# Two transformer layers on 8 cores: loads over two DMA queues, query stacks in halves, matmuls of zeros in TensorE's waits, and another order of steps

## The chip, the cores and the metric

One Trainium2 chip, all 8 cores, one program. Each core has TensorE (PE, with its weight loads PEld), VectorE (DVE), ScalarE (ACT), GpSimd (POOL), SyncE (SP) and 16 DMA engines. The metric is the device time in microseconds (us) of the slowest core. Lower is better.

## The reference, cut to what matters

Input x is 4 x 512 x 256. Two layers run one after the other, each with 16 heads of 16 dimensions, self-attention over 512 keys, cross-attention over 64 context rows, and an MLP of width 1024. Everything is float32.

```
for layer in (L0, L1):
    shift_a, scale_a, gate_a, shift_m, scale_m, gate_m = split(silu(cond) @ mod_w + mod_b, 6)
    q, k, v = split((ln(x) * (1 + scale_a) + shift_a) @ qkv_w + qkv_b, 3)
    x = x + gate_a * (softmax(q k^T / 4) v @ p_w + p_b)
    kc, vc = split(context' @ kv_w + kv_b, 2)        # context' is ln(context) in L1
    x = x + softmax((ln(x) @ q_w + q_b) kc^T / 4) vc @ c_w + c_b
    x = x + gate_m * (gelu((ln(x) * (1 + scale_m) + shift_m) @ w1 + b1) @ w2 + b2)
```

## The kernel before

Two cores share one batch element. Each core owns 256 of its 512 rows for the output, but computes layer 0 for all 512 rows, since layer 1 needs keys and values of all of them. So there are four chains: chain 0 (own 256 rows, layer 0), chain 1 (the other 256 rows, layer 0), and chains 2 and 3 (the two own tiles of 128 rows, layer 1). The cores exchange nothing.

Attention scores need more than bfloat16. Queries and keys are therefore split into three bfloat16 parts (`qpart` by GpSimd in `query_parts`, `kpart` by VectorE in `key_parts`), and the six products that matter are stacked in the contraction: `qst` and `kst` have 96 partition rows (6 terms of 16 dimensions) for each head. The stacks are written by DMAs from one place of on-chip memory to another, one for each term, on SyncE's queue. A unit of layer 0 is one of two chunks of 8 heads with all 512 columns: 6 DMAs of 128 KB in 128 rows of 1 KB for its keys and 6 for its queries. A unit of layer 1 is both chunks with 256 columns: 6 DMAs of 128 KB in 256 rows of 512 bytes each. One semaphore of `stack` stands for a unit's keys and queries together.

Attention runs in 16 groups of 4 (layer 0) or 8 (layer 1) heads: groups 0 to 3 are chain 0, 4 to 7 chain 1, 8 to 15 layer 1. For group g: `rows g j` multiplies queries by keys into the two PSUM banks R, and VectorE takes the row maxima (`maxima`). At the last of them GpSimd splits the maxima in parts (`max_parts`). `max_row g` turns them on TensorE, ScalarE copies them to `mrow`, and SyncE's queue issues a 6 KB DMA that puts them as three further rows under `qst`. Then `scores g kc` gives scores less their maximum, ScalarE takes exp into `ring`, `values g kc` multiplies by the values, `take_u` and `turn_u` bring the result out. `turn_o`, `proj`, `cross_*`, `fc1`, `fc2` are the rest of a chain. `prep 0` to `prep 6` are the products of the condition and the context: in order mod_a 0, mod_b 0, cross_kv 0, mod_a 1, context 1, mod_b 1, cross_kv 1.

One list, `STEPS`, sets the order on every engine: each engine walks through it and does its own part of each step, in order, with semaphore waits. `load` steps are SyncE's. In the kernel before all DMAs are issued by SyncE, in the order of the list.

Of the kernel before, what the change touches and what calls it, by code (L numbers as in the profile page):

```python
# [160 lines left out]
stat1 0, norm1 0, stat1 1, prep 0, norm1 1, load x 0, turn1 0, load cols 0, load const 0, load mod_a 0, load x 1,  # L161
load qk 0, load v 0, load rows 0, load mod_b 0, load ones 0, load context 0, load kv 0, turn1 1, k 0, load pqc 0,
load mod_a 1, k_parts 0, q 0, q_parts 0, prep 1, k 1, load mod_b 1, load rows 1, fold_b 0, add_p 0, add_p 1, k_parts 1,
q 1, prep 2, v 0, v 1, fold_p 0, rows 0 0, rows 0 1, rows 0 2, q_parts 1, rows 0 3, rows 1 0, max_row 0, rows 1 1,
rows 1 2, rows 1 3, scores 0 0, rows 2 0, rows 2 1, scores 0 1, rows 2 2, scores 0 2, load kv 1, load mlp 0, max_row 1,
rows 2 3, scores 0 3, load qk 1, values 0 0, load v 1, rows 3 0, values 0 1, values 0 2, prep 3, fold2 0 0, fold2 0 1,
fold2 0 2, fold2 0 3, rows 3 1, scores 1 0, values 0 3, take_u 0, rows 3 2, scores 1 1, max_row 2, rows 3 3, scores 1 2,
values 1 0, rows 4 0, scores 1 3, values 1 1, turn_u 0, load pqc 1, scores 2 0, values 1 2, values 1 3, take_u 1,
max_row 3, scores 2 1, values 2 0, prep 4, rows 4 1, scores 2 2, values 2 1, rows 4 2, turn_u 1, scores 2 3, values 2 2,
rows 4 3, scores 3 0, values 2 3, rows 5 0, take_u 2, scores 3 1, max_row 4, rows 5 1, scores 3 2, values 3 0, rows 5 2,  # L170
scores 3 3, values 3 1, turn_u 2, rows 5 3, scores 4 0, values 3 2, values 3 3, take_u 3, rows 6 0, scores 4 1,
values 4 0, max_row 5, rows 6 1, values 4 1, turn_u 3, scores 4 2, rows 6 2, turn_o 0, scores 4 3, rows 6 3, proj 0,
rows 7 0, scores 5 0, values 4 2, values 4 3, take_u 4, norm2 0, scores 5 1, max_row 6, values 5 0, rows 7 1, values 5 1,
turn2 0, scores 5 2, rows 7 2, cross_q 0, turn_u 4, rows 7 3, scores 5 3, cross_rows 0 0 0, cross_rows 0 0 1, scores 6 0,
max_row 7, cross_rows 0 1 0, cross_rows 0 1 1, values 5 2, values 5 3, cross_turn 0 0 0, scores 6 1, cross_turn 0 0 1,
# [5 lines left out]
fc1 0 6, cross_av 1, cross_norm 1 0, cross_norm 1 1, fc1 0 7, fc2 0 0, cross_proj 1, norm3 1, fc2 0 1, turn3 1, stat1 2,
fc1 1 0, fc1 1 1, fc1 1 2, fc1 1 3, norm1 2, fc1 1 4, turn1 2, k 2, k_parts 2, q 2, fc1 1 5, fc1 1 6, fc1 1 7, fc2 1 0,
fc2 1 1, rows 8 0, rows 8 1, rows 8 2, q_parts 2, rows 8 3, stat1 3, v 2, max_row 8, rows 9 0, norm1 3, rows 9 1,
load mlp 1, rows 9 2, turn1 3, scores 8 0, rows 9 3, rows 10 0, k 3, rows 10 1, rows 10 2, max_row 9, values 8 0,
rows 10 3, scores 8 1, k_parts 3, rows 11 0, v 3, scores 9 0, values 8 1, max_row 10, rows 11 1, take_u 8, scores 9 1,
rows 11 2, values 9 0, turn_u 8, rows 11 3, prep 5, rows 12 0, rows 12 1, max_row 11, scores 10 0, fold_p 1, values 9 1,
rows 12 2, fold2 1 0, take_u 9, scores 10 1, rows 12 3, values 10 0, turn_u 9, rows 13 0, scores 11 0, rows 13 1,
values 10 1, max_row 12, rows 13 2, take_u 10, scores 11 1, fold2 1 1, rows 13 3, factors 12, values 11 0, turn_u 10,
fold_b 1, rows 14 0, values 11 1, take_u 11, add_p 2, rows 14 1, max_row 13, scores 12 0, rows 14 2, rows 14 3,
scores 12 1, rows 15 0, values 12 0, turn_u 11, fold2 1 2, rows 15 1, scores 13 0, factors 13, values 12 1, add_p 3,  # L190
take_u 12, max_row 14, rows 15 2, rows 15 3, scores 13 1, values 13 0, turn_u 12, fold2 1 3, prep 6, max_row 15,
scores 14 0, values 13 1, take_u 13, scores 14 1, factors 14, factors 15, values 14 0, turn_u 13, scores 15 0,
values 14 1, take_u 14, scores 15 1, values 15 0, turn_u 14, values 15 1, take_u 15, turn_o 2, turn_u 15, proj 2,
norm2 2, turn_o 3, proj 3, turn2 2, cross_q 2, norm2 3, turn2 3, cross_rows 2 0 0, cross_q 3, cross_rows 2 0 1,
# [1121 lines left out]
```

## Time and profile before

| | |
|---|---|
| median of 3 runs | 289.4 us (285.87 to 290.8) |
| profiled execution, span of the slowest core | 288.5 us (cores: 280.3 to 288.5) |
| TensorE busy | 240.1 us, 83% |
| VectorE busy | 159.2 us, 55% |
| ScalarE busy | 107.3 us, 37% |
| GpSimd busy | 67.5 us, 23% |
| moved by DMA | 20.33 MB in 12987 packets |
| DMA sizes | w1, w2 and mod_b 1024 KB each, pqc 768, rows 640 and 256, mod_a, qk and kv 512, x and v 256, each stack term 128 |

The span is the time from the first to the last instruction of one execution on one core. The page gives no other time for that execution. A busy TensorE is not TensorE at its best: its clock has two levels, which the page gives as the share granted (1.00 is 2.4 GHz, 0.50 is 1.2 GHz), and an engine that runs at half clock shows as more busy. The stretch before 21 us has no clock record and is printed as 1.00.

### The profile page before, as it was taken

The numbers are of one execution on the slowest core, as the hardware profiler recorded it, in microseconds if no ns is written. First come the engines' busy times: TensorE is split into PE (matmuls) and PEld (weight loads), VectorE is DVE, ScalarE is ACT, GpSimd is POOL, SyncE is SP. The second block draws the span as 40 slices with busy tenths as digits, with TensorE's granted clock in tenths as the row PEclk, the third lists the DMA queues.
The fourth block names the chain that finished last, engine by engine and source line by source line (L and its number), as shares of the span: only waits on it lengthen the run. The fifth ranks groups of instructions, "written<-read, shape, count | busy, mean of one in ns | idle before, by whom it ended". The sixth has DMA issues, their size and how long they took to land.

```text
span 288.5 us, 4562 instructions; the slowest of 8 cores (280.3 to 288.5 us)
## 1 busy us (share of the span) xinstructions
PE 240.1 (83%) x1694; PEld 148.9 (52%) x1694; DVE 159.2 (55%) x325; ACT 107.3 (37%) x220; POOL 67.5 (23%) x142
## 2 busy tenths in 40 slices
...
PEclk9997985557799999999999999987979999999799
DMA  6999999921300000000000003970890000000000
GB/s 114 247 287 245 204 255 200 315 95 43 113 2 3 1 3 1 2 0 3 1 0 0 0 2 48 104 66 1 252 155 1 4 3 5 0 0 3 0 18 18
DMA packets 12987, 20.33 MB, mean 70 GB/s; under 512 B 1493, under 2 KB 10405, under 8 KB 12197
## 3 DMA queue, kind: packets, MB, share of 16 engines
...
q8 instruction: 13, 0.21, 0.3%
q14 instruction: 9, 0.07, 0.1%
...
## 4 chain that ended last, share of the span: by engine, by line
PE 44%; DVE 11%; DMA 5%; issue 3%; ACT 3%; POOL 3%; SPq 1%; POOLq 0%; DVEq 0%; ACTq 0%
PE PB L962 12%; PE A L962 10%; PE R L962 9%; PE OA L962 8%; DMA qst<-qpart 3%; PE MI L1142 2%; DVE cmax L822 2%; DMA qst<-mrow 2%; DVE wide L823 2%; DVE stat L637 1%; DVE tok L648 1%; DVE cqt L839 1%; DVE x L763 1%; POOL rstd L507 1%; DVE nmax L721 1%
## 5 line engine op out<-in xcount | busy, mean ns | idle before, releaser
L721 DVE TENSOR_REDUCE nmax<-R 128x1 f32<-128x512 f32 (+1 forms) x96 | 62.1, 685 | 26.9 <-PE R L962 26.0
L909 ACT ACTIVATE ring<-A 128x512 f32<-128x512 f32 x96 | 52.1, 596 | 39.0 <-PE A L962 36.3
L962 PE MATMUL R<-kst,qst 96*128 96x512 bf16 (+1 forms) x128 | 39.1, 390 | 12.3 <-DMA qst<-qpart 8.5
L962 PE MATMUL A<-qst,kst 99*128 99x256 bf16 (+1 forms) x256 | 33.5, 265 | 6.7 <-DMA qst<-mrow 6.5
L962 PE MATMUL OA<-ring,vaug 128*32 128x256 f32 (+1 forms) x512 | 32.0, 353 | 0.3 <-ACT u L916 0.3
L962 PEld LDWEIGHTS A<-qst,kst 99*128 99x128 bf16 x256 | 21.1, 104 | 18.3 <-DMA qst<-mrow 7.4
L962 PEld LDWEIGHTS R<-kst,qst 96*128 96x128 bf16 x128 | 11.0, 104 | 31.1 <-DVE nmax L721 15.3
L506 POOL TENSOR_SCALAR rstd<-mv 128x2 f32<-128x2 f32 (+1 forms) x12 | 2.3, 191 | 83.7 <-DVE mv L640 83.6
L557 POOL TENSOR_SCALAR mpart<-nmax 128x8 bf16<-128x8 f32 x16 | 3.2, 200 | 78.4 <-DVE nmax L721 57.0
L901 ACT CAST mrow<-MI 12x256 bf16<-12x256 f32 (+1 forms) x16 | 4.8, 299 | 41.4 <-PE MI L962 41.3
L962 PEld LDWEIGHTS OA<-ring,vaug 128*32 128x32 f32 x512 | 12.7, 113 | 10.9 <-issue 6.8
L962 PE MATMUL A<-feat,w 128*128 128x256 f32 (+1 forms) x64 | 13.8, 362 | 0.8 <-DVE feat L853 0.8
L956 ACT ACTIVATE wide<-PB,cols 128x256 f32<-128x256 f32 (+1 forms) x16 | 6.7, 420 | 19.1 <-PE PB L962 18.8
L962 PE MATMUL PB<-silu_c,ada_a 128*128 128x1 f32 x32 | 5.5, 301 | 9.4 <-DMA ada_a<-in_ada_a 9.4
L962 PE MATMUL PB<-feat,w 128*128 128x256 f32 (+1 forms) x64 | 11.9, 333 | 1.1 <-DVE feat L853 1.1
L962 PEld LDWEIGHTS A<-feat,w 128*128 128x128 f32 x64 | 10.9, 216 | 2.6 <-DVE feat L853 1.1
L956 ACT ACTIVATE wide<-A,cols 128x256 f32<-128x256 f32 (+1 forms) x16 | 6.7, 420 | 14.8 <-PE A L962 14.6
L944 ACT ACTIVATE wide<-wide 128x512 f32<-128x512 f32 x12 | 7.6, 630 | 12.3 <-DVE wide L823 12.3
L648 DVE TENSOR_SCALAR tok<-x,mv,rstd 128x256 f32<-128x256 f32 x20 | 7.5, 409 | 8.0 <-POOL rstd L507 7.9
L962 PEld LDWEIGHTS PB<-feat,w 128*128 128x128 f32 x64 | 9.8, 190 | 3.0 <-DVE feat L853 1.3
L962 PE MATMUL PB<-w,wide 128*128 128x256 f32 x48 | 10.8, 381 | 0.1
L962 PEld LDWEIGHTS PB<-silu_c,ada_a 128*128 128x128 f32 x32 | 5.4, 261 | 10.2 <-issue 10.2
...
## 6 DMA issues: line engine op xcount, KB each, us to landing
...
```

The source lines that it names most:

```text
L507: e.tensor_tensor(r, r, half[0:r.shape[0], 0:r.shape[1]], ALU.pow).then_inc(done, 1)
L557: link(e.tensor_scalar(m[0], f, 1.0, 0.0, ALU.mult, ALU.add))
L648: ins = e.tensor_scalar(dst[:, t, :], rows[:, t, :], mv[:, kind, par, t, 0:1], rstd[:, kind, par, t:t + 1], ALU.subtract, ALU.mult)
L721: e.tensor_reduce(to, r, AX.X, ALU.max, negate=True).then_inc(s_max, 1)
L822: link(e.tensor_reduce(cmax[:, k], s, AX.X, ALU.max))
L823: e.tensor_tensor(cp(c)[:, t, HC * k:HC * (k + 1)], s, cmax[:, k].unsqueeze(2).broadcast_to([P, HC, S]), ALU.subtract).then_inc(c_sub, 1)
L901: e.copy(mrow[0:m, g % 2, 0:n], MI[0:m, 0:n]).then_inc(mr_ready, 1)
L909: e.activation(ring[:, m % RING, :], A[:, m % 2, :], ACT.Exp).then_inc(exp_done, 1)
L944: e.activation(p, p, ACT.Exp).then_inc(c_exp, 1)
L956: e.activation(hid(c)[:, m, :], bank_h(c, m), GELU[LAYER_OF[c]], bias=col(LAYER_OF[c], "b1", m)).then_inc(h_ready, 1)
L962: return e.matmul(o, l, r, start=start, stop=stop, skip_group_check=True)
L1142: ins = e.transpose(MI[:, t * P:(t + 1) * P], u[:, g % 2, t * P:(t + 1) * P], ident)
```

## The change

- `load` becomes a function that takes an engine. A step `aload` is issued by ScalarE, in its own queue, at its place in the list; `load` stays SyncE's. Most weights become `aload`.
- Queries are stacked by chunk and half of the columns: `QU` has four units in layer 0 (own and other half of each chunk) and two in layer 1, keys (`KU`) two in layer 0 and four in layer 1. Each is 6 DMAs in 128 rows, of 512 bytes where it is a half. There are eight semaphores in place of four (`K_GATE`, `Q_GATE`). Group 0 waits for the keys of chunk 0 and the own queries of chunk 0 alone.
- In layer 0 the four query stacks are issued by ScalarE (`q_astack`); in layer 1 SyncE issues them (`q_stack`).
- Steps `warm after n`: three matmuls of zeros, 128 x 512 bfloat16, into the bank OA. (The second number isn't used by the code.) Ten such steps stand ahead of `prep 0`, five around `rows 0 0`, behind a wait for `v_ready`: 45 matmuls.
- In layer 1, k and q are projected by chunk, each into half a bank, and `k 2`, `q 2`, `k 3`, `q 3` lie between the `fc1` steps of chain 1.
- The order of the other steps is new: among others pqc, mod_b 1, rows 1 and v 1 are loaded later, `prep 1`, `prep 2` and `prep 3` stand between the first `rows`, `q_parts 1` and `q_parts 3` come after `rows 0 3`.

```
+ warm 0 530, warm 0 378, aload mod_a 0, warm 0 402, warm 0 381, warm 0 533, warm 0 330, load x 0, load x 1, stat1 0,
+ norm1 0, stat1 1, aload cols 0, load const 0, warm 0 376, load ones 0, silu, load context 0, aload qk 0, warm 0 249,
+ warm 0 383, warm 0 227, norm1 1, load kv 0, prep 0, load rows 0, aload mod_a 1, turn1 0, turn1 1, xt 0, xt 1, k 0,
+ k_parts 0, load mod_b 0, q 0, q_parts 0, k 1, aload v 0, q_astack 0, q 1, aload mlp 0, v 0, v 1, ident, k_parts 1,
+ q_parts 2, aload kv 1, warm 1 607, warm 1 661, warm 1 576, warm 1 718, rows 0 0, warm 1 620, rows 0 1, rows 0 2,
+ rows 0 3, q_astack 2, q_parts 1, prep 1, rows 1 0, prep 2, aload pqc 0, q_astack 1, q_parts 3, rows 1 1, q_astack 3,
+ max_row 0, prep 3, rows 1 2, rows 1 3, scores 0 0, rows 2 0, rows 2 1, rows 2 2, rows 2 3, scores 0 1, fold_b 0,
...
+ cross_proj 1, norm3 1, fc2 0 1, turn3 1, stat1 2, fc1 1 0, fc1 1 1, norm1 2, fc1 1 2, turn1 2, xt 2, k 2, k_parts 2,
+ q 2, q_parts 4, q_stack 4, fc1 1 3, k 3, fc1 1 4, fc1 1 5, k_parts 3, fc1 1 6, q 3, q_parts 5, fc1 1 7, fc2 1 0,
+ fc2 1 1, rows 8 0, rows 8 1, q_stack 5, rows 8 2, rows 8 3, stat1 3, v 2, rows 9 0, norm1 3, max_row 8, rows 9 1,
+ turn1 3, xt 3, scores 8 0, rows 9 2, rows 9 3, k 4, rows 10 0, rows 10 1, rows 10 2, load mlp 1, max_row 9, k 5,
...
+ norm2 2, take_u 15, turn_o 3, proj 3, turn2 2, cross_q 2, norm2 3, turn2 3, cross_rows 2 0 0, cross_q 3,
...
-        STACKED = (16 * 2 * NTERM, 16 * 2 * NTERM, 16 * 2 * NTERM, 16 * NTERM)
+        OWN, OTHER, ALL = slice(0, HALF), slice(HALF, N), slice(0, N)
+        KU = ((0, ALL, R[:, 1, :]), (1, ALL, A[:, 1, :]),
+              (0, OWN, half_bank(A[:, 1, :], 0)), (1, OWN, half_bank(A[:, 1, :], 1)),
+              (0, OTHER, half_bank(PB[:, 1, :], 0)), (1, OTHER, half_bank(PB[:, 1, :], 1)))
+        QP = ((0, ALL, R[:, 0, :]), (1, ALL, A[:, 0, :]),
+              (0, OWN, half_bank(A[:, 0, :], 0)), (1, OWN, half_bank(A[:, 0, :], 1)))
+        QU = ((0, OWN), (0, OTHER), (1, OWN), (1, OTHER), (0, OWN), (1, OWN))
+        K_GATE = (0, 1, 4, 5, 6, 7)
+        Q_GATE = (0, 2, 1, 3, 4, 5)
+        GATED = [16 * NTERM * (K_GATE.count(i) + Q_GATE.count(i)) for i in range(8)]
+        def stack_terms(e, dst, part, terms, ready, first, chunk, cs, gate):
+            for t, k in sorted(enumerate(terms), key=lambda term: term[1]):
+                e.wait_ge(ready, first + k + 1)
+                to = dst[HD * t:HD * (t + 1), :, cs].rearrange("d (i c) n -> d i c n", c=KC)[:, :, chunk, :]
+                ld(e, to, part[:, k, chunk, cs], stack[gate])
...
         @block.scalar
-            e.wait_ge(ld_cols, 16)
-            e.activation(silu_c, cols[:, 0:KC], ACT.Silu).then_inc(silu, 1)
             for step, *i in ORDER:
+                if step == "aload":
+                    load(e, *i)
+                elif step == "silu":
+                    e.wait_ge(ld_cols, 16)
+                    e.activation(silu_c, cols[:, 0:KC], ACT.Silu).then_inc(silu, 1)
+                elif step == "q_astack":
+                    stack_queries(e, i[0])
...
         @block.tensor
+                elif step == "warm":
+                    after = i[0]
+                    e.wait_ge(zeroed, 1)
+                    if after == 1:
+                        e.wait_ge(v_ready, 1)
+                    elif after == 2:
+                        e.wait_ge(x3, BEFORE[1])
+                    for _ in range(WARM):
+                        mm(OA[:, :], zeros[:, 0:P], zeros)
```

## Rows read from the trace of the kernel before

**Rows 1.** The view of the cores: span and mean granted clock.
```profile
core 0: 288.5 us, clock 0.917
...
core 6: 280.3 us, clock 0.927
```

**Rows 2.** The page's 40 slices (7.2 us each): granted clock and DMA share in tenths.
```profile
PEclk9997985557799999999999999987979999999799
DMA  6999999921300000000000003970890000000000
```

**Rows 3.** Windows: stretch, its length, busy us of each engine, granted clock, DMA share, GB/s.
```profile
30.00:35.00 5.00, 5.00 (x29) 3.50 (x28) 4.49 (x4) 1.07 (x2) 4.86 (x5) 1.00 1.13 205
...
53.80:65.90 12.10, 11.74 (x54) 4.20 (x55) 6.44 (x10) 4.57 (x9) 3.46 (x7) 0.51 0.50 189
...
176.90:193.80 16.90, 9.81 (x46) 8.14 (x45) 2.59 (x5) 2.26 (x5) 3.98 (x4) 0.94 1.01 93
```

**Rows 4.** TensorE's waits from 36 to 60 and 166 to 216 us: total, times, longest.
```profile
PE A L962 <- DMA qst<-mrow: 4.3, 1, 4.3
...
PE R L962 <- DMA qst<-qpart: 7.1, 1, 7.1
```

**Rows 5.** Timeline of TensorE: start us, us, engine, line, operation, out<-in, count.
```profile
9.39 3.55 PE L962 MATMUL PB<-silu_c,ada_a 128*128 128x1 f32 x16 [9.39 <-DMA ada_a<-in_ada_a]
...
15.89 6.34 PE L962 MATMUL R<-xt,w_qk 128*128 128x512 f32 x8 [0.73 <-ACT xt L873]
...
24.28 3.38 PE L962 MATMUL PB<-ada_b,silu_c 128*128 128x512 f32 x4
...
38.33 0.60 PE L962 MATMUL R<-kst,qst 96*128 96x512 bf16 x2 [1.45 <-DMA qst<-qpart]
...
53.77 1.03 PE L962 MATMUL A<-qst,kst 99*128 99x256 bf16 x4 [4.25 <-DMA qst<-mrow]
...
65.68 1.95 PE L962 MATMUL PB<-silu_c,ada_a 128*128 128x1 f32 x16
...
217.60 1.96 PE L962 MATMUL PB<-ada_b,silu_c 128*128 128x512 f32 x4
```

**Rows 6.** Timeline of SyncE's queue: issues of query stacks and of `mrow`.
```profile
24.86 3.83 SPq L416 DMA_DIRECT2D qst<-qpart  x6
...
46.01 0.78 SPq L416 DMA_DIRECT2D qst<-mrow  x1
```

**Rows 7.** The tile `qst` up to 70 us: one issue, min/median/max ns; time to landing.
```profile
L416 SPq DMA_DIRECT2D qst<-qpart x12: 597/605/1953, 24.9 to 41.8; - x12
...
DMA to landing us min/median/max: 7.5/9.5/11.7
```

**Rows 8.** Timeline of GpSimd, VectorE and ScalarE from 23 to 46 us.
```profile
23.04 0.62 POOL L571 TENSOR_SCALAR qpart<-wide 128x512 bf16<-128x512 f32 x1 [9.95 <-ACT wide L892]
...
25.69 1.15 POOL L576 TENSOR_TENSOR qpart<-wide,qpart 128x512 bf16<-128x512 f32 x1
...
38.85 5.06 DVE L721 TENSOR_REDUCE nmax<-R 128x1 f32<-128x512 f32 x8
...
44.86 0.20 POOL L560 TENSOR_TENSOR mpart<-nres,mpart 128x8 bf16<-128x8 f32 x1
...
45.62 0.36 ACT L901 CAST mrow<-MI 12x256 bf16<-12x256 f32 x1 [13.53 <-PE MI L962]
```

**Rows 9.** Timeline of the passage from layer 0 to layer 1, 160 to 200 us.
```profile
169.83 0.73 DVE L648 TENSOR_SCALAR tok<-x,mv,rstd 128x256 f32<-128x256 f32 x2 [1.20 <-POOL rstd L507]
...
173.50 3.69 PE L962 MATMUL A<-xt,w_qk 128*128 128x256 f32 x16 [0.73 <-ACT xt L873]
...
176.89 3.96 SPq L416 DMA_DIRECT2D kst<-kpart  x6
...
179.61 7.10 PE L962 MATMUL PB<-w,wide 128*128 128x256 f32 x32
...
196.20 3.16 PE L962 MATMUL A<-w_v,xt 128*128 128x256 f32 x8
```

More of the change, by code:

```diff
@@ L160 @@
 STEPS = """
[L161 to L175, printed above, removed]
@@ L181 @@
[L181 to L194, printed above, removed]
-cross_turn 2 0 0, cross_rows 3 0 0, cross_turn 2 0 1, cross_rows 3 0 1, cross_av 2, cross_norm 2 0, cross_turn 3 0 0,
@@ new lines @@
+max_row 1, fold_p 0, rows 3 0, scores 0 2, values 0 0, scores 0 3, aload pqc 1, rows 3 1, max_row 2, values 0 1,
+values 0 2, rows 3 2, fold2 0 0, scores 1 0, values 0 3, take_u 0, rows 3 3, scores 1 1, values 1 0, rows 4 0,
+scores 1 2, turn_u 0, max_row 3, scores 1 3, values 1 1, scores 2 0, aload mod_b 1, aload rows 1, rows 4 1, rows 4 2,
+values 1 2, values 1 3, take_u 1, scores 2 1, fold2 0 1, rows 4 3, rows 5 0, scores 2 2, turn_u 1, values 2 0,
+rows 5 1, scores 2 3, max_row 4, values 2 1, values 2 2, scores 3 0, values 2 3, rows 5 2, scores 3 1, rows 5 3,
@@ new lines @@
+take_u 2, scores 3 2, values 3 0, values 3 1, turn_u 2, fold2 0 2, scores 3 3, rows 6 0, max_row 5, add_p 0,
+scores 4 0, values 3 2, aload v 1, scores 4 1, values 3 3, take_u 3, prep 4, rows 6 1, scores 4 2, values 4 0,
+turn_u 3, rows 6 2, values 4 1, turn_o 0, scores 4 3, rows 6 3, proj 0, rows 7 0, scores 5 0, max_row 6, values 4 2,
+values 4 3, take_u 4, scores 5 1, turn_u 4, norm2 0, scores 5 2, rows 7 1, turn2 0, scores 5 3, values 5 0,
+values 5 1, rows 7 2, cross_q 0, values 5 2, fold2 0 3, rows 7 3, cross_rows 0 0 0, scores 6 0, cross_rows 0 0 1,
@@ L208 @@
 RUN = [0] * A0 + [A0] * (GROUPS - A0)
+Q_ORDER = [i[0] for step, *i in ORDER if step == "q_parts"]
 def build(nc, a, out):
```

255 lines of the change are left out of this document (137 added, 118 removed).

## The prediction

> **What bounds the kernel now.** First the cores: all lie between 280.3 and 288.5 us with a clock of 0.917 to 0.927 [rows 1], so one core stands for all; I read core 0. Then the 40 slices [rows 2]. The DMA share is full for the first eight slices (to about 55 us), again at 180 to 210 us, and nothing between. The clock is at half from the seventh slice (43 us), inside the first of these stretches, to the tenth. So two passages are set by transfers, and the rest, where the share is 0, by TensorE. Then the waits [rows 4]: TensorE stands 4.3 us for the first `mrow` and 7.1 us for the query stack of layer 1. The timeline says where [rows 5]: `rows 0 0` starts at 38.3 us, when its stack has landed, and `scores 0 0` at 53.8. From there to 65.9 TensorE is busy for 11.74 of 12.1 us at a granted 0.51, that is 1.2 GHz [rows 3]: bound by TensorE, at its low level. What it did before the fall were `rows` at the pace of VectorE, eight banks in 5.06 us [rows 8], behind a wait.
>
> **The start, up to `rows 0 0`.** What group 0 needs ahead of it in the queues sets this. Before, SyncE's queue held 7.3 MB up to that stack (the sizes of the table, summed to the sixth query term), landed at 38.3 us with the first data at about 3: 0.21 MB a us. Now pqc (0.77 MB) and the other half of the queries (0.38) are behind it, and mod_b 0 (1.0) is in the other queue beside it. That leaves 5.1 MB. 2.2 MB less at 0.21 is 10.5 us. Against that, the half stack moves in rows of 512 bytes. Layer 1's stacks, which do, ran at 93 GB/s with the DMA engines fully busy, where the 1 KB rows and loads of layer 0 ran at 205 [rows 3]: a row costs about the same whether 512 bytes or 1 KB. 0.38 MB at half rate costs 1.8 us more. So: 38.3 - 10.5 + 1.8 = 29.6 us. (The Trainium skill, "DMA: Bandwidth & Descriptors", Specifications, names 512 B as the least transfer for full rate; by that the 1.8 us would not be there. The rows speak against it, and the rows decide.)
>
> The other way round, by the instructions. 30 matmuls of zeros stand ahead of `prep 0`. Two 512-column bfloat16 matmuls take 0.60 us [rows 5] at 2.4 GHz, so at most 0.30 each; at 1.2 GHz I double the streaming part and take 0.43, an estimate (four of 256 columns took 1.03 there [rows 5]). That ends them between 10.5 and 14.5 us; mod_a lands at 9.4 now. I take 11.5, since the clock should rise within them: a loss of 2 us at `prep 0`. It comes back: `prep 0` took 3.55 us at the low level and `prep 3`, the same work, 1.95; `k 0` and `q 0` took 6.34, and by the 3.38 against 1.96 of one form [rows 5] they take 3.7. Together 4.2 us back. So `k 1` ends near 21 us. ScalarE then issues v 0 and six query terms: 6 x 0.64 us from 3.83 / 6 [rows 6], to 25.3 us, if ScalarE issues as fast as SyncE, which the trace doesn't show. The shortest query landing under load was 7.5 us after its issue, but with 2.2 MB less in the queues; at 4 to 7.5 us it is 29.3 to 32.8. Both ways meet near 30; I take 30.3, a gain of 8.0, with 28 and 34 as the ends. The twelve zero matmuls behind `v_ready` take 3.6 to 5.2 us, hidden under this wait if v lands by 26 us; if it doesn't, they cost up to 3.
>
> **From there to `scores 0 0`.** It took 15.5 us. Now ScalarE must issue twelve more stack DMAs (`q_astack 1` and `3`) before it may copy `mrow 0`, and GpSimd splits these queries only after `max_parts 0`. Eight maxima take 5.1 us; the maxima's parts end 1.1 us later (45.06 against 43.9) [rows 8]. GpSimd's unit took 3.8 us (23.04 to 26.84) [rows 8], a half one about 2, and its first part is there after 0.35. Twelve issues at 0.65 are 7.8 us, and the copy 0.36. Then SyncE's issue 0.78 [rows 6] and, with nothing of ScalarE's in the way, 2 us to landing (an estimate; the least price of the path). Sum: 5.1 + 1.1 + 0.35 + 7.8 + 0.4 + 0.8 + 2 = 17.5 us. TensorE fills it: `prep 1`, `prep 2` and `prep 3` now stand here, where `prep 1` and `2` ran ahead of `rows 0 0` before, at 3.9 to 5.3, 2 and 1.95 us; with sixteen banks at VectorE's 0.6 its own path is 16 to 18 us too. So `scores 0 0` at 30.3 + 17.5 = 47.8, 6.0 earlier than 53.8, and `prep 3` (1.95 us at 65.7) is already done: **7.9 us** at this point.
>
> The prices that the trace doesn't show: if ScalarE issued in half the time, 3.9 us more are gained. If `mrow 0` waits until every queue is empty, as it did in the one queue before (issued at 46.0, used at 53.8), 11.4 MB must land first, of which 1.5 MB in half rows costs double: 12.9 / 0.212 + 3 = 64 us; without the double price 57. Half way between is 7 us later than now.
> The Trainium skill ("DMA: Bandwidth & Descriptors", Issuing engines are not separate DMA queues) says that all queues end on the same 16 engines and that a second issuing engine saves issue time alone. The share of 0.9 to 1.1 agrees; it is why I count bytes and not queues. By that rule alone the second queue would give nothing, and the gain would be that of the order.
>
> **Layer 0 after that.** The same matmuls, bound by TensorE. Six load issues (pqc 1, mod_b 1, two of rows 1, v 1, qk 1) go from SyncE into ScalarE's stream between exponentials, at about 0.65 us each at most; ScalarE is busy for 4.57 of 12.1 us [rows 3] and 37% of the span. Hidden; uncovered they cost 4. GpSimd's later folds and `add_p 1` have nothing near behind them. I count 0. Whether the clock stays up after `scores 0 0` I leave at as before.
>
> **Layer 1.** Its `tok` is there at 170.6 us, sixteen projections took 3.69 us from 173.5 on, and twelve issues with both chunks ran from 176.9 on; `rows 8` began at 193.8 [rows 3, 4, 9]. TensorE had ended its `fc2` at 186.7. Now `k 2` and `q 2` are one chunk, 0.9 us each, after three `fc1` instead of five (2 x 0.92 earlier). Turn, `xt`, projection, copy and first part behind 170.6 take 0.7 + 0.6 + 0.9 + 0.4 + 0.3 us (estimates from those 3.69 and the like), so key issues start near 173.8; twelve issues at 0.66 (3.96 / 6) end at 181.7. The bytes of before took the 16.9 us of the window [rows 3], half of them 8.5: 182.3. Whichever is later, and 2 us to land: 183 to 185. That is before TensorE is done with `fc1` and `fc2`, so the wait of 7.1 us goes. Late next is gate 5 for `rows 9`: 24 issues at 0.66 end at 189.6 and land at 191.6 to 194.8, while `rows 8` and `v 2` last to 191.7. I take 1 us of new wait (0 to 3). The half clock behind the wait (v 2 took 3.16 us [rows 9], at 2.4 GHz some 1.8) gives 1.3. Sum: 7.1 - 1 + 1.3 = **7.4 us**. `load mlp 1` still stands ahead of `mrow 9`, so that wait stays. The keys of tile 3 are twelve issues instead of six, 4 us more on SyncE ahead of `mrow 10`, which has that much slack. The tail has the same work: 0, within 1 either way.
>
> **Sum.** 288.5 - 7.9 - 7.4 = 273.2 us of span. The median of the runs lies 0.9 above the span profiled: **274 us**.
>
> **The rivals.**
> - *The clock holds.* The zeros and the preps keep TensorE at 2.4 GHz past `scores 0 0`. The half clock of 53.8 to 65.9 and 69.3 to 76.1 holds some 18 us of work, worth 9 at most. 266 us. For it: TensorE stands less than before. Against: the clock fell during `rows`, whose pace VectorE still sets.
> - *The queues are the bound, not their number.* `mrow 0` waits for all that is issued: 53.8 + 7 instead of - 6, less `prep 3` and layer 1: 288.5 + 7 - 1.95 - 7.4 + 0.9 = 287 us. For it: share at 1.0, a landing of 7.8 us for 6 KB. Against: mlp and kv are in the other queue.
> - *Layer 1 gains nothing.* Its 24 issues and 512-byte rows end the first gate no earlier than TensorE plus 7 us. 281.5 us. Against: only half must land for `rows 8`.
> - *Slower: ScalarE is held in its queue.* One issue took 1.95 us where the queue was full [rows 7]. Behind 2.5 MB of mlp and kv, the 18 query issues ahead of `mrow 0`'s copy would cost 1.95 each, from 27.5 on: 35 us, so `scores 0 0` at 65.6: 288.5 + 11.8 - 1.95 - 7.4 + 0.9 = 292 us. It turns the sign from a mean of 1.8 us an issue on: the gain elsewhere is 1.95 + 7.4 = 9.35 us, so `scores 0 0` has to come after 63.1, and 63.1 less 27.5 and the 3.2 of copy, issue and landing is 32.4 us for 18 issues. Against: the median was 0.61.
>
> **How the numbers follow.** Forecast 274: 0.52. Clock holds, 266: 0.14. Queues, 287: 0.18. Layer 1 without gain, 281: 0.09. ScalarE held, 292: 0.07. What a measurement can tell from no change here is about 2%, 5.8 us: faster means below 283.6. The forecast's case (0.50 of it), the clock's 0.14, layer 1's 0.08 and 0.02 of the queues' give 0.74; within 2% 0.20; slower 0.06. The range runs from 265 (the clock's) to 287, the queues' middle.
>
> **What would show it.** `rows 0 0` at 30 and `scores 0 0` at 48 us; `k 0` at 0.49 us or less a pass rather than 0.8; `mrow 0` landing about 2 us after its issue; ScalarE issues of 0.65; `rows 8` directly behind `fc2`, with no wait for `qst`. What would make it wrong: ScalarE's issues at above 1.5 us, gate 0 later than 34, a new half-clock stretch in layer 0, or `rows 9` more than 3 us late.

## The result, and the profile after

The changed kernel took 307.4 us in the median of five runs (300.2 to 312.8), the kernel before 290.4 beside it (285.9 to 292.3). The ratio of comparable runs is 1.043, with a 95% interval from 1.037 to 1.049: slower by 4.3%, where 274 us were forecast. Some runs of any of these kernels were disturbed by a lower clock on one die; medians and ranges hold them, ratios and what is called comparable leave them out, and the profiled execution (300.3 us, span 298.5) is not one of them.

The view of the cores, kernel after, answers to [rows 1]: the mean clock is hardly another, the span is.
```profile
core 0: 291.3 us, clock 0.935
...
core 6: 298.5 us, clock 0.903
```
The 40 slices of after (7.5 us each), against [rows 2]. The third slice (15 to 22 us) has a DMA share of 0.1 in the midst of the start, and half the clock; then the share is full, as before. A new half-clock stretch stands near 220 us.
```profile
PEclk9859597857999999998999999997957999999599
DMA  6919999803161000200000001335320000000001
```

To place the loss I took the start of the same steps in every core's timeline, and the median of the eight cores (us from the start of the span):

| | rows 0 0 | scores 0 0 | turn_u 0 | turn_u 7 | k 2 | rows 8 0 | last scores | end |
|---|---|---|---|---|---|---|---|---|
| before | 38.4 | 52.6 | 74.4 | 128.6 | 171.4 | 191.6 | 237.9 | 284.7 |
| after | 37.6 | 57.8 | 74.9 | 136.2 | 180.0 | 194.8 | 248.2 | 295.0 |

The differences of these stretches are -0.8, +6.0, -4.7, +7.1, +1.0, -5.4, +7.1 and 0: a loss of 10.3 us. Up to `turn_u 0` nothing is gained (the -4.7 holds `prep 3`, which now stands ahead of `scores 0 0`, and two steps that now come behind `turn_u 0`; I haven't split the rest). The passage into layer 1 gains 5.4 of the 7.4 us forecast, and the two long stretches of attention lose 7 us each.

**The start.** TensorE of after, core 6 (the form of [rows 5]):
```profile
1.18 8.98 PE L991 MATMUL OA<-zeros 128*128 128x512 bf16 x30 [1.18 <-DVE zeros L794]
10.00 1.84 PE L991 MATMUL PB<-silu_c,ada_a 128*128 128x1 f32 x16
...
16.98 6.68 PE L991 MATMUL R<-xt,w_qk 128*128 128x512 f32 x8 [2.71 <-DMA w_qk<-in_qk]
...
30.48 3.78 PE L991 MATMUL OA<-w_v,xt 128*128 128x256 f32 x8 [3.38 <-DMA w_v<-in_v]
34.05 3.18 PE L991 MATMUL MI<-w_v,xt 128*128 128x256 f32 x8
37.28 2.54 PE L991 MATMUL OA<-zeros 128*128 128x512 bf16 x11
39.66 0.60 PE L991 MATMUL R<-kst,qst 96*128 96x512 bf16 x2
```
The zeros do their work on `prep 0` (1.84 us where it took 3.55 [rows 5]), which ends at 11.8 instead of 12.9. Then TensorE waits 2.71 us for `w_qk`, and `k 0` and `q 0` run at the low level all the same (the granted clock is 0.50 from 13.0 us on, before this wait begins at 14.3). It waits again for `w_v`, and twelve zeros (eleven in the trace) stand in front of `rows 0 0`. ScalarE of the same core says why the weights are late: its stream holds the loads in program order, and `silu` is among them.
```profile
7.41 0.20 ACT L900 ACTIVATE silu_c<-cols 128x2 f32<-128x2 f32 x1 [4.44 <-DMA cols<-in_cols]
7.42 0.33 ACTq L430 DMA_DIRECT2D w_qk<-in_qk  x1
...
25.42 0.35 ACTq L430 DMA_DIRECT2D w_v<-in_v  x1
```
`silu` waits 4.4 us for `cols`, which went out behind mod_a, and `w_qk` can go out only then; it lands 9.5 us later. The idle slice of the DMA engines (a share of 0.09 and 0.00 in 17 to 19 and 19 to 22 us) follows from that: the next transfers of both queues stand behind work that needs `w_qk`, the key stack and mod_b on SyncE behind `k_parts 0` (21.98 us), `w_v` on ScalarE behind `k 1` (25.42).

**From `rows 0 0` to `scores 0 0`.** ScalarE, SyncE and TensorE of the same core, in order of time:
```profile
46.81 8.65 ACTq L430 DMA_DIRECT2D qst<-qpart  x12
...
55.51 0.36 ACT L930 CAST mrow<-MI 12x256 bf16<-12x256 f32 x1 [24.85 <-issue]
```
```profile
55.89 0.78 SPq L430 DMA_DIRECT2D qst<-mrow  x1
```
```profile
58.49 1.03 PE L991 MATMUL A<-qst,kst 99*128 99x256 bf16 x4 [0.18 <-DMA qst<-mrow]
```
Twelve issues of 0.72 us hold the copy of `mrow 0`; the row lands 2.6 us behind its issue. This is the forecast's chain, 18.8 us instead of 17.5, but it begins at 39.7 and not at 30.3.

**Layer 1.** TensorE of core 6 behind `fc2`, then SyncE's queue:
```profile
195.89 0.60 PE L991 MATMUL R<-kst,qst 96*128 96x256 bf16 x4
...
201.41 0.39 PE L991 MATMUL R<-kst,qst 96*128 96x256 bf16 x2 [1.52 <-DMA qst<-qpart]
...
217.53 0.61 PE L991 MATMUL R<-kst,qst 96*128 96x256 bf16 x2 [1.18 <-DMA kst<-kpart]
...
218.78 3.52 PE L991 MATMUL PB<-silu_c,ada_b 128*128 128x1 f32 x16
222.16 3.76 PE L991 MATMUL PB<-ada_b,silu_c 128*128 128x512 f32 x4
```
```profile
209.53 0.76 SPq L430 DMA_DIRECT2D qst<-mrow  x1
210.40 9.24 SPq L430 DMA_DIRECT2D kst<-kpart  x12
219.69 14.90 SPq L430 DMA_DIRECT2D qst<-mrow  x3
```
The wait of 7.1 us [rows 4] is gone, and `rows 9` waits 1.5. Then twelve key issues stand 9.2 us ahead of `mrow 10`; TensorE waits for the keys, the clock falls (1.00 from 208 to 217.5 us, 0.53 and 0.50 behind it), and `prep 5` takes 7.1 us: its second half 3.76, where it took 1.96 before [rows 5]. The wait isn't needed for that: core 5 doesn't wait for keys there, and its `prep 5` falls to 0.50 and takes 6.0 us as well.

The stacks of layer 1 no longer fill the DMA engines. They move in rows of 512 bytes as before, but 64 KB to an issue instead of 128, and land 2.6 us behind the issue in the median, where it was 5.0 (keys) and 8.6 (queries). The window of the stacks, core 6, against the third of [rows 3]:
```profile
184.00:200.00 16.00, 15.01 (x72) 12.29 (x70) 6.42 (x16) 3.31 (x7) 4.84 (x12) 1.00 0.38 95
```
The same GB/s took a share of 1.01 before and takes 0.38 now; why isn't shown.

### The profile page after: what moved, and what is told of

Same layout as the page of the kernel before. It is cut to its first block, busy times and chain, and to the rows that moved or that the text cites. A ratio compares the mean times of both kernels' runs of the same rounds, so it can differ in the third digit from the quotient of the medians.

```text
span 298.5 us, 4725 instructions; the slowest of 8 cores (290.9 to 298.5 us)
## 1 busy us (share of the span) xinstructions
PE 253.7 (85%) x1738; PEld 157.8 (53%) x1739; DVE 158.7 (53%) x334; ACT 108.1 (36%) x222; POOL 67.5 (23%) x154
## 4 chain that ended last, share of the span: by engine, by line
PE 53%; DVE 16%; DMA 10%; issue 6%; POOL 6%; ACT 3%; SPq 3%; ACTq 2%; POOLq 0%; DVEq 0%
PE PB L991 13%; PE R L991 12%; PE A L991 12%; PE OA L991 10%; DVE nmax L748 4%; DMA w_qk<-in_qk 3%; SPq L430 3%; DMA cols<-in_cols 2%; DMA w_v<-in_v 2%; PE MI L991 2%; DVE cmax L851 2%; ACTq L430 2%; DMA qst<-mrow 2%; DVE wide L852 1%; DVE tok L675 1%
## 5 line engine op out<-in xcount | busy, mean ns | idle before, releaser
L748 DVE TENSOR_REDUCE nmax<-R 128x1 f32<-128x512 f32 (+1 forms) x96 | 61.4, 685 | 23.7 <-PE R L991 23.2
L991 PE MATMUL R<-kst,qst 96*128 96x512 bf16 (+1 forms) x128 | 36.1, 370 | 9.1 <-DVE nmax L748 6.0
L991 PE MATMUL A<-qst,kst 99*128 99x256 bf16 (+1 forms) x256 | 33.8, 265 | 2.2 <-DMA qst<-mrow 0.9
L991 PE MATMUL OA<-ring,vaug 128*32 128x256 f32 (+1 forms) x512 | 29.2, 337 | 1.2 <-ACT u L945 1.1
L991 PEld LDWEIGHTS A<-qst,kst 99*128 99x128 bf16 x256 | 20.3, 105 | 17.2 <-ACT ring L938 6.5
L991 PEld LDWEIGHTS OA<-ring,vaug 128*32 128x32 f32 x512 | 13.3, 110 | 8.9 <-issue 5.8
L675 DVE TENSOR_SCALAR tok<-x,mv,rstd 128x256 f32<-128x256 f32 x20 | 8.4, 451 | 9.7 <-POOL rstd L533 9.7
L991 PE MATMUL OA<-zeros 128*128 128x512 bf16 x44 | 12.3, 444 | 1.2 <-DVE zeros L794 1.2
L991 PEld LDWEIGHTS A<-feat,w 128*128 128x128 f32 x64 | 11.8, 235 | 2.4 <-DVE feat L882 1.1
L664 DVE BATCH_NORM_STATS2 stat<-x 128x6 f32<-128x256 f32 x20 | 7.7, 419 | 5.8 <-DMA x<-in_x 5.5
```

What stands on the lines that cost most here:

```text
L664: ins = e.bn_stats(stat[:, kind, par, t, :], rows[:, t, :])
L675: ins = e.tensor_scalar(dst[:, t, :], rows[:, t, :], mv[:, kind, par, t, 0:1], rstd[:, kind, par, t:t + 1], ALU.subtract, ALU.mult)
L748: e.tensor_reduce(to, r, AX.X, ALU.max, negate=True).then_inc(s_max, 1)
L991: return e.matmul(o, l, r, start=start, stop=stop, skip_group_check=True)
```

## The experiments

All begin from the code of after; "old order" is the order of before written in its steps, loads and stacks on SyncE. Times are medians beside those of the kernel before on the same chip.

**Which part.** The zeros removed:
```diff
-warm 0 530, warm 0 378, ..., warm 1 607, warm 1 661, warm 1 576, warm 1 718, rows 0 0, warm 1 620, rows 0 1
+rows 0 0, rows 0 1
```


> The kernel after without its 45 matmuls of zeros, all else kept. Theory A (the zeros only lie on TensorE's path, their heat is lost again before k 0): rows 0 0 comes 2.5 to 3 us earlier (15 matmuls behind v_ready took 2.54 + 0.81 us), scores 0 0 as much, since ScalarE's twelve issues hang on the maxima of group 0; 297 us against 300. Rival B (the zeros hold the clock for what follows them): k 0 and q 0 stay at 6.7 us, but rows and the preps behind rows 0 0 run at half clock; 301 to 303.

Measured 301.8 us, ratio 1.040 (1.026 to 1.054); `rows 0 0` at 36.5 and `scores 0 0` at 58.8. So `rows 0 0` comes 1.1 us sooner, not the 2.5 to 3 of theory A (it then waits for its stack), and `scores 0 0` 1.0 later: without zeros the first half of `prep 1` takes 3.41 us in every core, with them 1.84 in six of eight. The zeros cost and bring about the same, and the slowdown is not theirs.

Then the whole old order, and before's order from `scores 0 0` on or up to `stat1 2`:
```diff
-STEPS = after's order
+STEPS = before's order                                  (e2_old_order)
+STEPS = after's up to scores 0 0, before's behind       (e3_new_start)
+STEPS = before's up to stat1 2, after's behind          (e4_new_layer1)
```


> The code of the kernel after (half stacks, eight semaphores, k and q of layer 1 by chunk) with the step order of the kernel before, all DMAs on SyncE, no zeros. Theory A (the order is what costs the ten us): 288 to 291, as before: 24 query issues for 12 in layer 0 put scores 0 0 later by up to 4 us, the first gate of layer 1 lands 3 us earlier. Rival B (the pieces cost, not the order: half stacks in 512-byte rows, eight semaphores): 296 to 300.

> The kernel after up to scores 0 0, and everything behind it in the order of the kernel before. Theory A (the start costs next to nothing net, since turn_u 0 comes at 74.9 after against 74.4 before, medians of the cores; what costs is the order in the middle of layer 0, where turn_u 7 comes 7 us later, and in layer 1): 289 to 292. Rival B (the start, scores 0 0 at 58 for 53, is the loss): 295 to 299.

> The order of the kernel before in layer 0 (one queue, no zeros) and that of the kernel after from stat1 2 on. Theory A (layer 1 wins 5 us at rows 8 and gives 6 back up to the last scores, by prep 5 at half clock and by twelve key issues ahead of mrow 10): 290 to 293, with the gain at rows 8 and the loss at the last scores both there. Rival B (the loss of layer 1 came from layer 0's delay or clock): 283 to 286.

e2: 286.5 us against 289.3. The new code alone (semaphores, half stacks, projections by chunk) brings `rows 0 0` from 38.4 to 33.8 and shortens `k 2` to `rows 8 0` from 20.2 to 16.1, without the new order. But `scores 0 0` stays at 53.0: `mrow 0` is issued at 48.57 behind both halves. e3: ratio 0.996 (0.990 to 1.001), `scores 0 0` at 59.7, 6.7 behind e2, of which 3.7 are left at the end: that is the price of the new start. e4: 0.999 (0.993 to 1.006): `k 2` to `rows 8 0` 14.8, but `rows 8 0` to the last scores 49.0 where e2 takes 46.9, so its 1.3 us come back as a loss. Neither part has the 4.3%; what is left to look at is the middle.

**The middle.** Loads behind `scores 0 0` back on SyncE; and, apart from it, the old order with after's steps between `scores 0 0` and `stat1 2` alone:
```diff
-aload pqc 1, ... aload mod_b 1, aload rows 1, ... aload v 1, ... aload qk 1
+load pqc 1, ... load mod_b 1, load rows 1, ... load v 1, ... load qk 1      (e5_loads_sync)
```


> The kernel after, with every load behind scores 0 0 issued by SyncE again in place of ScalarE (pqc 1, mod_b 1, rows 1, v 1, qk 1), at the same place of the list. Theory A (the order of attention steps itself costs: turn_u 0 to turn_u 3 took 23.5 us after, 18.3 before): that stretch stays at 23 to 24, 299 to 300 us in all. Rival B (load issues between exponentials hold ScalarE, and with it the scores): it falls to 19 to 20, 295 to 296 us.

> Old order up to scores 0 0 and from stat1 2 on, between them the order of the kernel after; all DMAs on SyncE, no zeros. Theory A (the order of the middle costs by itself, in short waits of TensorE for VectorE, GpSimd and ScalarE): turn_u 0 to turn_u 7 in 60 to 62 us in place of 54.0, 292 to 295 us. Rival B (it costs only after the new start, with loads on ScalarE): 54 to 56 us there, 286 to 288.

e5 took 300.7 us in its comparable run (299.7 to 317.3 in all), after 300.2 and 300.3; in its profile `turn_u 0` to `turn_u 3` is 23.5 us, as in after, where before takes 18.3. ScalarE's issues aren't the cause. e11 took 292.7 and 292.9 us in its comparable runs, the kernel before 286.1 and 289.2, and `turn_u 0` to `turn_u 7` is 61.2 us against 54.0 in e2: the order by itself costs it. By the median of the cores at the end, against e2, the parts one by one are: start +3.7 (e3), middle +8.3 (e11), layer 1 -1.2 (e4). That makes 10.8 of the 15.2 us between e2 and after; the other 4.4 no part shows alone. TensorE's waits in 72 to 136 us of e11, core 0 (total, times, longest):
```profile
PE R L990 <- DVE nmax L747: 1.6, 4, 0.7
PE MI L990 <- issue: 1.1, 1, 1.1
PE PB L1231 <- DVE wide L851: 1.0, 1, 1.0
PE R L998 <- DVE tok L783: 0.9, 1, 0.9
PE PB L1035 <- DVE feat L718: 0.7, 1, 0.7
PE A L990 <- ACT ring L937: 0.7, 2, 0.5
```
Core 3 has the same but for `tok`, and so has after: a property of the order. The sums of the windows, core 3, first 72 to 134 us of e11, then 72 to 128 us of e2, both at a granted clock of 0.98 to 1.00:
```profile
sum 62.00, PE 56.28 PEld 27.84 DVE 40.58 ACT 37.50 POOL 10.73; mean PE 8.04 PEld 3.98 DVE 5.80 ACT 5.36 POOL 1.53
```
```profile
sum 56.00, PE 54.44 PEld 27.90 DVE 40.25 ACT 35.39 POOL 7.00; mean PE 9.07 PEld 4.65 DVE 6.71 ACT 5.90 POOL 1.17
```
Of 6 us more, 4.1 are idle (5.7 against 1.6) and 1.8 busy: by the order, `scores 1 3` and `values 1 1`, which stood ahead of `turn_u 0`. No wait is over 1.1 us. The next run moves four steps.
```diff
-max_row 3, scores 1 3, values 1 1, scores 2 0, rows 4 1, rows 4 2, values 1 2, ... rows 4 3, rows 5 0, scores 2 2
+scores 1 3, values 1 1, scores 2 0, max_row 3, rows 4 1, values 1 2, rows 4 2, ... rows 4 3, scores 2 2, rows 5 0
-turn_o 0, scores 4 3
+scores 4 3, turn_o 0
```


> e11_new_middle with four steps of its middle moved: rows 4 2 behind values 1 2, rows 5 0 behind scores 2 2 (no two rows in a row on TensorE), max_row 3 three steps further from turn_u 0, turn_o 0 one step further from turn_u 3. Theory A (the middle of the new order costs its 7 us in the short waits that a step has for the one just ahead of it): the waits at 76.6 (1.06), 79.8 and 80.4 (0.57 + 0.21), 83.4 and 90.4 (0.66 + 0.21) and 96.8 (0.69) of core 3 go, 3.4 us in all, and turn_u 0 to turn_u 7 falls from 61.2 to about 58; the run takes about 3 us less than e11 (289 to 290 of profiled span become 285 to 286). Rival B (VectorE and ScalarE are late in any order of this stretch, the waits only change place): 61 us again. Rival C (the waits go, but the rest of the 7 us is the granted clock): 58 with cores at a clock under 1.0 in 72 to 137.

294.1 us, ratio 1.015 (1.006 to 1.024). `turn_u 0` to `turn_u 3` fell from 23.5 to 22.0, and to `turn_u 7` from 61.2 to 60.5, not to 58. The waits of e15, core 3:
```profile
PE R L990 <- DVE nmax L747: 0.4, 2, 0.2
...
PE PB L1035 <- DVE feat L718: 0.7, 1, 0.7
PE PB L990 <- ACT feat L955: 0.6, 1, 0.6
```
The pairs of `rows` and the wait of 1.1 us for the bank that `turn_u 0` had filled are gone, 2.3 us, as the first theory has it; the wait at `turn_o 0` stayed, and new ones came behind it. Moving the steps repairs about 1.5 us where they stand and half of it is given back. So the loss is the order's, two thirds of it idle time in short waits, but I can name a step for no more than 1.5 of its 7 us.

**The start.** The loads ahead of `silu`, old order behind `scores 0 0`; and the same with the other half of the stacks late (below):
```diff
-warm 0 530, ..., aload mod_a 0, ... aload cols 0, ... silu, ... aload qk 0, ... aload v 0
+aload cols 0, aload mod_a 0, aload qk 0, aload v 0, warm 0 530, ... silu          (e12_early_loads)
```


> The start of the kernel after with the first mend alone (cols, mod_a, qk and v issued by ScalarE ahead of silu), the rest in the old order. Theory A: k 0 at 14.5 to 15.5 and rows 0 0 at 32 to 34 in place of 39.7, but scores 0 0 still 19 to 20 us behind it, near 53; 283 to 285 us. Rival B (loads contend, the stack of the first gate lands no earlier): rows 0 0 at 37 or later, 287 to 289.

> The start of the kernel after with two mends, the rest in the old order: ScalarE issues cols, mod_a, qk and v ahead of silu, and query parts and stacks 1 and 3 stand behind max_row 1. Theory A (the start lost to ScalarE's stream: qk issued at 7.4 us behind silu's wait, v at 25.4 behind k 1, mrow 0 behind twelve issues): k 0 at 14.5 to 15.5, rows 0 0 at 32 to 34, scores 0 0 at 44 to 47 in place of 59.7, 278 to 281 us. Rival B (two queues contend for the same engines, so nothing lands earlier): rows 0 0 at 37 or later, 285 or more.

e12: 286.8 us (285.4 to 288.1), where 283 to 285 were expected and the kernel before has 286.1 and 289.2 in its comparable runs: no clear gain. `scores 0 0` comes 5 us sooner than in e3 (54.7 for 59.7), the end 3.3. TensorE, core 0:
```profile
13.63 3.67 PE L992 MATMUL R<-xt,w_qk 128*128 128x512 f32 x8 [0.76 <-ACT xt L908]
...
30.25 0.61 PE L992 MATMUL R<-kst,qst 96*128 96x512 bf16 x2 [3.47 <-DMA qst<-qpart]
...
35.21 3.41 PE L992 MATMUL PB<-silu_c,ada_b 128*128 128x1 f32 x16
38.49 3.59 PE L992 MATMUL PB<-ada_b,silu_c 128*128 128x512 f32 x4
...
51.64 1.06 PE L992 MATMUL A<-qst,kst 99*128 99x256 bf16 x4
```
Here the forecast's start is seen: `k 0` and `q 0` in 3.67 us in five cores (5.2 to 5.3 in the others), `rows 0 0` at 30.3 in this core (32.7 in the median). Yet `scores 0 0` comes 22 us behind, at 54.7: the three preps now stand here, `prep 1` at the low level for 6.9 us. e10 missed what I expected: 292.3 and 292.6 us in its comparable runs, slower than the kernel before (286.1 and 289.2), `scores 0 0` at 56.8, 22.2 behind `rows 0 0`, without the twelve issues in ScalarE's way. So with the preps in this place TensorE's own path is as long as the issues were: removing one brings nothing while the other stands. `turn_u 0` to `turn_u 3`, 18.0 us in e12, took 20.0 to 26.5 in the cores of e10: TensorE waits 2.0 to 4.3 us for a row of maxima that SyncE issued behind the twelve late stack issues (at 74.7 us in core 6), and the clock falls behind the wait (0.50 in 80 to 85 us of core 3). e9 below meets the same.

**Zeros alone, and zeros where TensorE stands.**
```diff
+warm 0 1 (10 times) at the start, warm 1 1 (4 times) ahead of rows 0 0, warm 1 1 behind it       (e6_zeros_alone)
-rows 0 1, rows 0 2, ... rows 0 3, rows 1 0, ... rows 1 1, rows 1 2, rows 1 3, scores 0 0, rows 2 0, rows 2 1
+warm 1 1 behind each of these rows, four behind rows 1 3                                          (e8_zeros_in_rows)
```


> The old order in the new code (the run that gave 286.5 us), plus the 45 matmuls of zeros at their places of the kernel after (30 ahead of prep 0, 15 around rows 0 0). Theory A (their heat is gone before k 0, and the 15 lie on the path): rows 0 0 and scores 0 0 come 1 to 3 us later, 287 to 289 us. Rival B (they lift the clock of k, q, v or of the rows): 2 us or more faster than 286.5.

> The old order in the new code, with 3 zero matmuls after each of the steps rows 0 1 to 1 2, 2 0 and 2 1, and 12 after rows 1 3, where TensorE waits for VectorE and for the first mrow. Theory A (the clock falls in the rows for want of work and stays down until 66 to 76 us; filling the waits keeps it up): scores 0 0 as before, scores 0 0 to turn_u 0 in 13 to 16 us in place of 20.8, 280 to 282 us. Rival B (zeros don't hold the clock, or lie on the path): 287 to 290.

e6: ratio 0.994 (0.990 to 0.999), no better than e2 (286.5): `rows 0 0` at 38.3 against 33.8, and cores at 0.911 to 0.945. No core waits for `w_qk` there, and yet `k 0` and `q 0` take 3.67 us in one core alone and 5.1 to 6.7 in the others. e8: 285.1, expected 280 to 282, ratio 0.985 (0.978 to 0.992), cores at 0.958 to 0.988. Windows of core 3, first e2, then e8:
```profile
42.00:50.00 8.00, 3.15 (x6) 0.42 (x4) 3.87 (x6) 1.45 (x2) 0.80 (x4) 0.50 1.22 166
50.00:58.00 8.00, 6.57 (x22) 2.63 (x23) 3.90 (x7) 3.48 (x7) 0.00 (x0) 0.50 0.79 308
58.00:66.00 8.00, 8.00 (x61) 3.83 (x59) 3.98 (x9) 1.85 (x5) 5.73 (x8) 0.71 0.28 100
```
```profile
42.00:50.00 8.00, 5.86 (x26) 2.26 (x24) 4.14 (x7) 1.65 (x2) 0.80 (x4) 1.00 1.21 178
50.00:58.00 8.00, 7.45 (x36) 3.36 (x40) 4.64 (x8) 3.49 (x7) 0.00 (x0) 0.79 0.75 288
58.00:66.00 8.00, 7.97 (x74) 4.25 (x70) 5.76 (x13) 4.10 (x9) 5.74 (x8) 1.00 0.30 102
```
With zeros between the rows the clock is at 2.4 GHz where the work bound by TensorE begins, and `scores 0 0` to `turn_u 0` takes 17.5 us instead of 20.8.

**The other half of the stacks.** Old order, no zeros:
```diff
-q_parts 0, q_parts 1, q_stack 0, q_stack 1, ... q_parts 2, q_parts 3, q_stack 2, q_stack 3, ... max_row 1
+q_parts 0, q_stack 0, ... q_parts 2, q_stack 2, ... max_row 1, q_parts 1, q_parts 3, q_stack 1, q_stack 3
```


> The old order in the new code, with the query parts and stacks of the other half (units 1 and 3, not needed before rows 4 0) moved behind max_row 1. Theory A (issues and rows of the other half hold the first mrow: rows 0 0 to scores 0 0 took 19.2 us against 14.2): scores 0 0 at 47 to 48 in place of 53, and 3 to 5 us of it at the end: 282 to 284 us. Rival B (what follows is bound by TensorE at half clock and by the loads, so that the lead is lost until turn_u 0): 286.

280.4 us (279.2 to 282.6) against 288.9, ratio **0.971 (0.963 to 0.978)**: faster than both kernels. SyncE, core 3:
```profile
43.30 0.79 SPq L429 DMA_DIRECT2D qst<-mrow  x1
...
54.38 7.52 SPq L429 DMA_DIRECT2D qst<-qpart  x12
```
`mrow 0` is issued 5 us sooner than in e2, and `scores 0 0` is at 46.8: 12 us behind `rows 0 0` instead of 19. Of these 6 us 5.3 are still there at `rows 8 0` and 4.1 at the end (275.7 in the median of the cores, e2 279.8, before 284.7).

Both gains together, then the halves behind `max_row 0`, without and with zeros:

> Old order in the new code with both edits: the other half's query stacks behind max_row 1 (280.4 us alone, scores 0 0 to turn_u 0 in 21.7 us) and zero matmuls between and behind the rows of groups 0 and 1 (17.5 us there). Theory A (the two are independent: one brings scores 0 0 forward, the other keeps the clock at 2.4 GHz behind it): scores 0 0 at 47, turn_u 0 at 64 to 65, 276 to 278 us. Rival B (scores 0 0 earlier makes turn_u 0 wait for something else, the loads of mlp or the second mrow): 280.

> e7_other_half_late with the parts and stacks of units 1 and 3 moved from behind max_row 1 to behind max_row 0. Their 12 issues of some 0.7 us then lie on SyncE between the transfers of mrow 0 and mrow 1 (42.7 and 53.6 us in e7), not between mrow 1 and mrow 2. Theory A: nobody needs units 1 and 3 sooner, so the time is that of e7, ratio 0.97, scores 0 0 at 47 and turn_u 0 at 68.5. Rival B: the parts now stand in VectorE's and GpSimd's queues ahead of the maxima of group 1, scores 0 0 stays but max_row 1 and turn_u 0 come 2 us later, ratio 0.977.

> e13 with the 12 zero matmuls of e8 between the rows of groups 0 to 2. In e9, where the stacks stood behind max_row 1, TensorE waited 3.1 us at 65.7 for the transfer of mrow 2 (issued at 65.38 behind 12 issues of 8.44 us and two weight loads), the clock fell to 0.52 for 70 to 75 us and turn_u 0 to turn_u 3 took 24.0 instead of 18. Theory A (that wait was the whole loss of e9): it goes here, turn_u 0 stays near 66 and turn_u 0 to turn_u 3 is 18 again, time 2 to 3 us under e13, ratio 0.962. Rival B (the zeros only bring the drop of the clock forward or back, whatever waits): turn_u 0 to turn_u 3 stays over 20 and the time is that of e13 or longer.

They don't add up. e9: 285.5 us, expected 276 to 278, where the kernel before has 286.1 and 289.2 in its comparable runs; 282.4 in the median of the cores where e7 has 275.7. e13: ratio 0.980 (0.973 to 0.987). e14: 0.990 (0.984 to 0.996). TensorE, core 3, e9, e13 and e14 in this order:
```profile
70.59 1.03 PE L991 MATMUL A<-qst,kst 99*128 99x256 bf16 x4 [4.66 <-DMA qst<-mrow]
```
```profile
65.98 1.03 PE L990 MATMUL A<-qst,kst 99*128 99x256 bf16 x4 [1.20 <-DMA qst<-mrow]
```
```profile
65.75 1.03 PE L991 MATMUL A<-qst,kst 99*128 99x256 bf16 x4 [4.25 <-DMA qst<-mrow]
```
And what stands in SyncE's queue at that time, e14:
```profile
46.38 7.47 SPq L430 DMA_DIRECT2D qst<-qpart  x12
53.89 0.58 SPq L430 DMA_DIRECT2D w_kv<-in_kv  x1
54.52 0.89 SPq L430 DMA_DIRECT2D w<-in_w  x2
56.77 0.77 SPq L430 DMA_DIRECT2D qst<-mrow  x1
```
One row of maxima is late. In e13 and e14 it is `mrow 1`, issued behind 2.5 MB of weights, and it released TensorE 10.6 and 9.0 us later (issued at 55.37 and 56.77). In e9, with the stacks later, it is `mrow 2`, issued at 65.44 behind the twelve stacks and 0.75 MB of weights, and released TensorE 5.2 us later. Where TensorE comes sooner it stands longer for the row (4.3 us in e14, 1.2 in e13), and the clock is low behind the wait (0.50 in 66 to 72 us of e14; in e13 it was 0.50 ahead of it too). In e14 and e13, where my expectation had this wait gone, the twelve issues had pushed the weights ahead of `mrow 1` instead: I had moved the collision, not removed it. Would the second queue help? (The two expectations say `mrow 2`; it is `mrow 1` here.)
```diff
-load kv 1, load mlp 0, max_row 1, ... load qk 1, values 0 0, load v 1
+aload kv 1, aload mlp 0, max_row 1, ... aload qk 1, values 0 0, aload v 1
```


> e14_halves_early_zeros with the four weight loads of the stretch (kv 1, mlp 0, qk 1, v 1; 0.5 + 2.0 + 0.5 + 0.25 MB) issued by ScalarE into its own queue at the same places of the order. In e14 the transfer of mrow 2 was issued at 56.77 us behind these 3.3 MB in one queue and TensorE waited for it to about 65 (4.3 us), at a DMA share of 0.98. Theory A (a small transfer waits for what stands ahead of it in its own queue, and a second queue lets it past): the wait falls under 1 us, turn_u 0 comes at 67 to 68 instead of 73.1, the time is about 5 us less than e14's, ratio 0.97. Rival B (both queues share the 16 DMA engines, which are full): the wait stays at 3 us or more and the ratio is that of e14, 0.99. Rival C (ScalarE's issues hold up its copies and exponentials): the wait goes and comes back as waits for ScalarE, ratio 0.985.

> e13_halves_early with the same four weight loads on ScalarE's queue, without zeros. Theory A: the wait of 1.2 us for mrow 2 goes and with it the half clock between 60 and 72 us in part, turn_u 0 falls from 72.2 to about 68.5, the value of e7, ratio 0.97. Rival B: no change, ratio 0.98. What e16 has below e17 is what the zeros bring when nothing waits for the queue: 2 us by e8, nothing by the rival.

e16: ratio 0.987 (0.979 to 0.995), the wait 3.2 us instead of 4.3. e17: 0.973 (0.964 to 0.981), the wait 0.4 instead of 1.2 and `turn_u 0` 2 us sooner. The window of 60 to 66 us, core 3, e16:
```profile
60.00:66.00 6.00, 2.81 (x21) 1.26 (x20) 1.56 (x6) 1.04 (x2) 0.00 (x0) 0.70 0.98 325
```
The row no longer stands behind the weights in its queue, but the engines are full (0.98, 325 GB/s), and it released TensorE 7.0 us after its issue (57.31 to 64.32), in e14 9.0. The second queue is worth about 1 us of wait in either; the ratios with and without it overlap, so no gain in time is shown. And zeros bring nothing here: the cores of e16 end 5.5 us behind those of e17. 1.8 of that is there at `turn_u 7`; the rest comes behind it, and I haven't separated it.

The Trainium skill ("DMA: Bandwidth & Descriptors", Queues, rings and completion order) says that each DMA engine takes turns between the queues it has work for, packet by packet. If the turns are short, a row of 6 KB passes the other queue's transfers, as it passed the stacks in after (2.6 us). Behind weights e16 took 7.0 us; how long the turns last with them, no run here shows.

## Why the prediction was wrong

**The first step that failed: the start, -8.0 us; measured -0.8.** I counted bytes ahead of the stack at a constant 0.21 MB a us, and took both ways meeting near 30 us as support. Neither looked at what stands in ScalarE's stream *between* the issues: `silu` waits for `cols` and `qk` behind it, and `v` stands behind `k 1`, which needs `qk`. The DMA engines stood idle in a slice that my rate took as full. "It comes back" failed too: the zeros' clock was gone before `k 0` (6.68 us, forecast 3.7), and at 13.0 us, before the wait for `w_qk`; e6, without that wait, is slow in seven cores, and e12 is fast in five. What decides it stays open. "v lands by 26 us" failed (TensorE had it at 30.5), and the price that I had set for it, up to 3 us of zeros on the path, came to 1.1 (e1). e12, with the loads ahead of `silu`, brings `rows 0 0` to 30.3 in core 0 and 32.7 in the median, and so shows the late loads as the cause of the late start. The 1.8 us for rows of 512 bytes had no ground either: I read 93 GB/s as what such rows can do, but layer 1 of after moves them at 95 with a share of 0.38, and the half stacks of layer 0 went at 175 GB/s in 55.5 to 56.5 us. So these rows did not show what I read from them.

**`scores 0 0` 17.5 behind; measured 18.8 in core 6, 20.2 in the median.** The chain was right in its parts: 12 issues at 0.72 for 0.65, landing 2.6 for 2. But I noted only that it "took 15.5" before and was now longer, and didn't ask what it would be in the old order without the other half: 12.1 (e7). The preps on TensorE, which I did sum ("16 to 18 too"), run in part at the low level, and with them TensorE's own path is 22 us (e10, e12).

**"The same matmuls, bound by TensorE. I count 0"; measured +7.1.** None of my rivals held it. A share of 97% busy in the old order was that order's property: it has 1.6 us idle in 56, the new one 5.7 in 62. The pairs of `rows` and the bank shared by `turn_u 0` and `max_row 3` were to be read in the diff. The cover that I checked was that of ScalarE's issues, which was right (e5).

**Layer 1: -7.4; measured -5.4 and then +7.1.** The wait went, one of 1.5 came (forecast 1), `rows 8` stands directly behind `fc2`. 4.1 of the gain come with the new code in the old order (e2), 1.3 with the order. What failed is "4 us more on SyncE ahead of `mrow 10`, which has that much slack": the twelve issues took 9.2 us, and TensorE waited for the keys. e4, with the same order, loses 2 us of it. The further 4 to 5 that after loses go with the low clock behind 215 us: core 0 of after, which kept 1.00 there, took 49.9 us for the stretch, core 6, at 0.68 and 0.64 in 215 to 230 us, took 55.0. Why one core falls and another doesn't stays open; core 5 fell without a wait for keys, so the late keys are not shown as the cause.

**The rivals.** "ScalarE is held in its queue" had the sign but not the cause: issues took 0.72, not 1.95. "The clock holds" was wrong for after, as its zeros stand too early; e8 shows it for zeros in another place. "The queues are the bound" was wrong for `mrow 0` (2.6 us to landing) and right for later rows in e9, e13, e14 and e16. The time of after lies outside the range by three misses of about one size. Between forecast and spans of after stand some 26 us: by the table 8.4 are lost up to `turn_u 0` (forecast -7.9, measured +0.5), 8.1 in the middle (forecast 0), 9.1 in layer 1 (forecast -7.4, measured -5.4 and +7.1).
